# Expert first layer: one product over four experts' lists, or four products of 32 columns in column groups

### What does this kernel compute?

```python
logits = jnp.einsum('bgtd,des->bgtes', grouped, controller)
...
perm = (logits == jnp.max(logits, axis=-3, keepdims=True)).astype(x.dtype)
...
dispatched = jnp.einsum('bgtd,bgtes->bgesd', grouped, perm)
inner = jax.nn.relu(jnp.einsum('bgesd,desf->bgesf', dispatched, f1) + bias)
intermediate = jnp.einsum('bgesf,esfd->bgesd', inner, f2)
out = jnp.einsum('bgesd,bgtes->bgtd', intermediate, perm)
```

### What was edited?

The product of a quad and a chunk becomes four products, one for each expert: 32 columns of weights (its own), 32 moving columns (its own list), and 32 output partitions of the bank, so that each lies in a column group of its own. The hidden units of a quad then fill 32 columns in place of 128; relu works on 128x32, and `inner` has 32 columns a quad. The tile keeps its size.

```diff
-        inner = sb("inner", [P, QUADS, Q * GROUPS])
+        scratch = sb("inner", [P, QUADS * Q * GROUPS])
+        inner = scratch[:, 0:QUADS * GROUPS].rearrange("p (i g) -> p i g", g=GROUPS)
...
                 for k in range(C):
-                    mm = nc.tensor.matmul(out[:, 0:P], f1_at(i)[:, k, :],
-                                          by_set[:, k, q, m // 2, :, m % 2].rearrange("p h l g -> p h (l g)"),
-                                          start=(k == 0), stop=(k == C - 1))
+                    for a in range(Q):
+                        mine = slice(a * F, (a + 1) * F)
+                        mm = nc.tensor.matmul(out[mine, 0:GROUPS], f1_at(i)[:, k, mine],
+                                              by_set[:, k, q, m // 2, a // 2, m % 2, a % 2],
+                                              start=(k == 0), stop=(k == C - 1))
                 mm.then_inc(f_full, 1)
...
                         mm = nc.tensor.matmul(out[q * GROUPS:(q + 1) * GROUPS, a, m % 2 * WIDTH:(m % 2 + 1) * WIDTH],
-                                              inner[mine, i, a * GROUPS:(a + 1) * GROUPS],
+                                              inner[mine, i, :],
                                               f2_at(part, i // 2)[mine, at:at + WIDTH], start=True, stop=True)
...
-                nc.scalar.activation(inner[:, i], ps_f[u % 3][:, 0:P], ACT.Relu, bias=bias1[:, i:i + 1]
+                nc.scalar.activation(inner[:, i], ps_f[u % 3][:, 0:GROUPS], ACT.Relu, bias=bias1[:, i:i + 1]
                                      ).then_inc(f_free[u % 3], 1)
```

More of the change, by code:

```diff
@@ L1306, in expert_ffn @@
         rows = wide[:].rearrange("p (h d e) -> p h d e", d=D, e=2)
-        inner = sb("inner", [P, QUADS, Q * GROUPS])
+        scratch = sb("inner", [P, QUADS * Q * GROUPS])
+        inner = scratch[:, 0:QUADS * GROUPS].rearrange("p (i g) -> p i g", g=GROUPS)
         stats, mv, rstd = sb("stats", [P, 6]), sb("mv", [P, 2]), sb("rstd", [P, 1])
         veps, minus_half, best = sb("veps", [P, 1]), sb("minus_half", [P, 1]), sb("best", [P, L // TG])
-        xnT = inner[:].rearrange("p q n -> p (q n)")[:, 0:C * L].rearrange("p (c n) -> p c n", c=C)
+        xnT = scratch[:, 0:C * L].rearrange("p (c n) -> p c n", c=C)
         AREA = QUADS * WIDTH
@@ L1316, in expert_ffn @@
         f2_late = experts.y[:, 0:B * T * D].rearrange("p (s n) -> p s n", n=D)
-        sums_out = inner[:].rearrange("p q n -> p (q n)")[:, 0:L * C].rearrange("p (v n) -> p v n", n=WIDTH)
+        sums_out = scratch[:, 0:L * C].rearrange("p (v n) -> p v n", n=WIDTH)
         def f1_at(i):
```

### What did one profiled run look like?

One profiled execution on the slowest core, in us unless ns is written; L12 is line 12 of the kernel. 1 busy time (PEld: TensorE's weight loads), 2 busy tenths in 40 slices (PEclk: granted clock), 3 DMA queues, 4 the chain that ended last, 5 costly groups with the idle time before them and its releaser, 6 DMA issues. The chain is left out here.

```text
span 466.7 us, 9633 instructions; the slowest of 8 cores (459.5 to 466.7 us)
## 1 busy us (share of the span) xinstructions
PE 425.1 (91%) x3406; PEld 306.1 (66%) x3406; DVE 291.3 (62%) x633; ACT 295.6 (63%) x817; POOL 101.9 (22%) x123
## 2 busy tenths in 40 slices
PE   6799999988998999899987779999999979999975
PEld 5578885745765666678533456777777655698742
DVE  4675468676777787878847733666676375401495
ACT  2436369677687878797948655666667236544583
POOL 2611100011101210101121632433345342000036
PEclk9999899999899999999999789999999999999999
DMA  8987603856076808385001360140000019632405
GB/s 200 261 195 191 148 0 70 200 156 142 8 175 201 181 10 191 111 181 194 2 1 26 103 214 3 17 165 2 2 1 1 1 44 316 246 138 91 139 4 181
DMA packets 34078, 52.67 MB, mean 113 GB/s; under 512 B 5247, under 2 KB 13567, under 8 KB 34031
## 3 DMA queue, kind: packets, MB, share of 16 engines
q1 hardware_dynamic: 34031, 52.06, 41.0%
HBM read 33.17 MB, written 2.10 MB: 76 GB/s over the span
## 5 line engine op out<-in xcount | busy, mean ns | idle before, releaser
L657 ACT ACTIVATE sa_prob<-sa_prob,sa_top 128x512 f32<-128x512 f32 x128 | 92.4, 723 | 44.8 <-DVE sa_top L559 43.6
L559 DVE CUSTOM_DVE_ANT_0 sa_prob<-sa_ps_s,sa_bias 128x512 f32<-128x512 f32 x128 | 85.7, 687 | 23.9 <-PE sa_ps_s L362 14.0
L372 PEld LDWEIGHTS sa_ps_t<-shared_ident,sa_prob 128*128 128x128 f32 x512 | 60.8, 142 | 37.4 <-ACT sa_prob L657 26.2
L372 PE MATMUL sa_ps_t<-shared_ident,sa_prob 128*128 128x128 f32 x512 | 78.9, 278 | 2.4 <-ACT shared_y L495 2.3
L362 PE MATMUL sa_ps_s<-sa_stack 128*128 128x512 f32 x128 | 61.1, 480 | 2.2 <-DVE sa_top L559 1.6
L495 DVE COPY shared_y<-sa_ps_t 128x512 f32<-128x512 f32 x62 | 42.8, 690 | 19.5 <-PE sa_ps_t L372 19.2
L1014 PE MATMUL ca_ps_f<-ca_fc_split,ca_oT 128*128 128x512 f32 x192 | 53.2, 413 | 1.2 <-DVE tokens L1141 1.2
L1207 ACT ACTIVATE ca_prob<-ca_ps_s,ca_ntop 128x120 f32<-128x120 f32 x128 | 44.8, 367 | 4.8 <-DVE ca_ntop L1113 4.5
L904 POOL TENSOR_TENSOR ca_prob<-ca_prob,ca_rtotal 128x480 f32<-128x480 f32 x32 | 33.6, 1049 | 62.4 <-DVE ca_rtotal L1119 62.4
L332 PE MATMUL sa_ps_m<-early_xT_high,sa_w_parts 128*128 128x512 f32 x128 | 41.1, 403 | 6.0 <-DVE sa_split L532 5.1
L295 POOL TENSOR_TENSOR tokens<-tokens,sa_o 128x512 f32<-128x512 f32 x8 | 10.3, 1282 | 155.0 <-DVEq L576 155.0
(11 more groups left out here) (165 smaller groups left out, 751.3 us busy)
## 6 DMA issues: line engine op xcount, KB each, us to landing
sa_stack<-sa_split SPq DMA_DIRECT2D x128, 128.0 KB, 2.4
shared_y<-in_f SPq DMA_DIRECT2D x32, 256.0 KB, 6.6
sa_bias<-in_skewed SPq DMA_DIRECT2D x16, 448.0 KB, 7.8
late_f<-in_f SPq DMA_DIRECT2D x24, 256.0 KB, 4.9
cross_fc<-in_fc SPq DMA_DIRECT2D x1, 2048.0 KB, 12.1
late_f_last<-in_f SPq DMA_DIRECT2D x8, 256.0 KB, 4.8
tokens<-in_x SPq DMA_DIRECT2D x4, 256.0 KB, 3.9
sa_raw<-in_wq SPq DMA_DIRECT2D x4, 256.0 KB, 4.7
```

Source lines behind the costliest of these rows:

```text
L372: tr = nc.tensor.transpose(ps_t[m % 3][:, t * P:(t + 1) * P], prob[:, h % PROBS, t, j * P:(j + 1) * P], ident[:])
L559: nc.vector.tensor_tensor_reduce(prob[:, hh % PROBS, t, :], ps_s[n % 3][:], bias[:, h % BIASES, off:off + L], -1.0, -LOWEST, ALU.add, ALU.min,
L657: nc.scalar.activation(tile, tile, ACT.Exp, bias=top[:, n % (2 * T):n % (2 * T) + 1], scale=-1.0, accum_out=total[:, cc, t, a:a + 1]).then ...
```

### How fast was the old version?

| | |
|---|---|
| time, median of 3 runs | 466.73 us (466.69 to 467.43) |
| profiled execution, its own time | 468.6 us |
| its span, slowest core | 466.7 us (cores 459.5 to 466.7) |
| TensorE busy | 425.1 us, 91% |
| VectorE busy | 291.3 us, 62% |
| ScalarE busy | 295.6 us, 63% |
| weight loads of TensorE | 306.1 us, 66% |

### What was expected?

TensorE was taken to bound the expert stage; the first layer falling from 29.8 to 18.4 us would save 11 us, so 466.7 less 11 gave 456 us, 8 in 10 between 449 and 466.

### Did it help?

New time over old: 1.024, so slower.

The changed kernel takes 477.6 us (median of 4 runs, 476.2 to 480.1) against 467.1 us before: slower, ratio 1.024 with a 95% interval of 1.021 to 1.027. The profiled execution took 476.2 us, and its slowest core's span is 474.3 us. Some executions of any of these kernels are slowed by a lower clock on one die; the times and ratios here leave those out.

The account below looks back on a forecast made before the run.

Parts of the forecast that it names:

- The pace should be 13 to 25 ns: First layer of the expert stage: a load and product every 13 to 25 ns, 13 to 26 us in place of 29.8.
- I take 18 ns: Pace chosen for the first layer's 1024 small products: 18.4 us in all, 11 us saved.
- The rows behind it: Profile rows cited for the pace: combine products 27 ns a record, loads 7 ns apart, second-layer records 13 ns with loads.
- The strongest way to the other side: First layer: loads don't overlap, or 2048 instructions come at no less than 35 ns a pair; 36 us, kernel 473; slower 0.13 overall.
- weight loads of the array that don't overlap: First layer: loads of 128 rows don't overlap when nothing streams behind them; kernel 473 us; no chance of its own.
- The second layer's later weights are asked for earlier too ... so I expect no new wait.: Second layer: its later weights are requested earlier, in step with the products, so no new wait was expected.
- the sum: The forecast's arithmetic for the kernel: 466.7 us less 11 saved on the first layer, 456 us.
- The four column groups do overlap: First layer: 32 moving columns stream in about 28 ns a record, or 7 if the four groups overlap.
- ScalarE did not become the limit: Expert stage: ScalarE near the limit, relus at 0.3 us, 14 us in all, under TensorE's 18.4 + 2.6 us.
- the stage lies on the path that sets the end: Expert stage: what its loop loses comes off the kernel's end nearly one for one; 17.68 us of transposes behind it untouched.

### Why was the prediction wrong?

The prediction was 456 us, from 449 to 466, with 0.82 for faster; the kernel takes 477.6 us against 467.1.

**The main cause.** TensorE runs out of instructions. The change puts 1024 pairs of a weight load and a product where 256 stood. They are executed at 10 ns a pair at full clock, 128 pairs in 1.3 us, but their instructions come in blocks of 256 (128 pairs), one every 3.4 to 4.9 us. The chain of waits of the changed kernel holds eleven pauses with no releaser, 18.8 us in all, against 13.5 us saved on the first layer. On the eight cores every pause longer than 0.2 us ends 1.2 to 1.6 us after a 16 KB packet of instructions has landed. With the products joined two by two (64 columns, 512 pairs) the same work took 463.0 us, 4 us less than before the change. With the 1024 pairs kept and four times the columns moved in each, the products took as long as before the change (31.4 us against 29.6), the pauses stayed (10.1 us on the slowest core), and the kernel took 478.4 us. It is the number of instructions in a short stretch that costs, not the small products.

**"The pace should be 13 to 25 ns" a pair, "I take 18 ns".** This step failed: the first layer, at 18.4 us, was to save 11 us. The rows behind it were short: 32 products of the combine, 8 loads, 128 products of the second layer. None is longer than one block of 128 pairs, so each shows how fast TensorE executes what it holds, not how fast it is supplied. Executing is even faster than assumed (10 ns). Over the stage the first layer and the pauses come to (45.0 - 10.1) / 1024 = 34 ns a pair. One of the rows was also misread: the 128 products of the second layer's last four sets, taken as 13 ns each, do not fit between 438.01 and 439.66 us. The chain goes over to VectorE there, but only 88 of them have started, and the last ends at 440.9; they start every 20 ns, not every 13. At 20 ns the forecast would still have been a gain, of 9 us. (By its rows the first layer took 29.6 us before, where the prediction has 29.8.)

**"The strongest way to the other side": instructions come at no less than 35 ns a pair, 473 us.** This was the case that came about, and the 34 ns above lie within 1 ns of it. That is in part luck. No row was given for the 35 ns, and the 34 ns hold the delay by the weight loads; without the loads the same sum gives 29 ns ((40.0 - 10.7) / 1024). It stood beside another, weight loads of the array that don't overlap, which did not come about. It deserved more than a small chance: the rows that the forecast rested on held no run of several hundred pairs at the assumed pace, and the change needed one of 1024.

**"The second layer's later weights are asked for earlier too ... so I expect no new wait."** This failed in a way that wasn't thought of. In the profile no pause of TensorE is ended by a weight load, but their 4.5 MB share the DMA engines with the instructions. With these loads left out the changed kernel took 470.9 us (ratio 1.009, against 1.024) and the longest pause of the slowest core was 2.5 us, not 4.6. The kernel before the change gains nothing certain by that (ratio 0.998, 0.993 to 1.002). So of the loss of 10.5 us some 5 are left without the loads; by the mean length of the stage on the eight cores it is 2.4 us of 8.1.

**The clock was left out of the sum.** The granted clock is 1.00 until TensorE first stops, and 0.50 from 406 to 440 us, nearly to the end of the first layer. A pair costs 13.5 ns in place of 10, and a set of the second layer 1.09 us in place of 0.64. The second layer's part of the chain rises by 5.7 us; 1.3 us of that is work that lay beside VectorE's evictions before. The Trainium skill, "TensorE: Matmul & The Clock Gate", section "Part 1: The HAM clock gate", says that activity releases the throttle and idling brings it back; the order in this trace, stop first and clock after, agrees. The pauses do not need the low clock: in the kernel with four times the columns in each product the clock was 1.00 for most of the stage, and they came all the same. How much they would cost at full clock with 32 columns was not tried, so the clock's own share of the loss stays open.

**What held.** The four column groups do overlap: a pair takes 10 ns, where a full-array product took 114 ns. ScalarE did not become the limit: a relu of 32 columns takes 0.29 us, estimated as 0.3. And the stage lies on the path that sets the end: the transposes behind it took the same 17.68 us, and the 9.8 us by which the way to them grew on the slowest core shows as 7.6 us in the two profiled spans (466.7 and 474.3 us), as this core came to the stage 1.9 us earlier than the slowest one before.

### What carries over to other kernels?

Splitting a product multiplies instructions, and a burst in a trace shows how fast they execute, not how fast they arrive. Before splitting, divide the new count of TensorE instructions in the stage by 256 and allow about 4 us for each block, more where large loads run. Here that gives 10 blocks (1024 pairs and 256 of the second layer), 40 us, for a stretch that took 35.3 before; it took 40.0 us without the late weight loads and 45.0 with them. Split only as far as the supply goes: two column groups gained 0.8% where four lost 2.4%.

### What did the runs show of the hardware that was not expected?

- Instructions of TensorE came in packets of 16 KB, 256 instructions. With all late weight loads left out a block still started only every 3.5 to 4.2 us on the slowest core, and took 0.9 to 1.4 us itself, while the engine stood idle for 2 us between bursts. On the eight cores of the changed kernel the closest two blocks of this stage started 3.4 us apart. At about 30 ns a pair five blocks ran without a pause.
- TensorE went on 1.2 to 1.6 us after a block had landed, at all 76 pauses of the changed kernel's eight cores.
- Weight loads that fill the DMA engines (share 1.01) doubled the first pause, from 2.1 us without them to 4.2 us in the mean of the eight cores. The block's transfer was hardly longer (0.9 to 1.5 us against 0.9 to 1.3); it started 0.6 to 2.9 us after TensorE's stop, and without the loads 0.2 to 0.7 us before it.
- A load and a product of 128 rows and 32 columns, in column groups taken in turn, execute every 10 ns at full clock and every 13.5 ns at half, with 16 moving columns as with 32.
